# Earlier small loads, an earlier token count, and reordered rows in an attention and expert kernel

## The diff under test

- The condition rows (cond4) and the query bias (bq_row) are loaded before x instead of behind it, each with a semaphore of its own, and the condition transposes and u_col wait for these alone.
- The token count runs on VectorE behind the second z split, its sum over partitions on TensorE ahead of the fourth z tile, and the running counts (rank) behind the third z split; what follows is spread over the first softmax tiles and the value tiles.
- In batches after the first, the three steps of one gate row are placed between value tiles instead of behind the first row tile.
- In the last row tile, two of the three steps of a gate row move behind the probability splits. GpSimd's product for the last expert rows comes one tile earlier, and its gate scatter comes behind the two last row scatters. VectorE's split of weight unit 1 comes behind that of expert 0's rows.

```diff
+            sp.dma_start(cond4[:], A["cond"]).then_inc(ld_cond, 16)
+            sp.dma_start(bq_row[:], A["bq2"]...partition_broadcast(P)).then_inc(ld_bq, 16)
             sp.dma_start(x_in_flat, x_v[0][...]).then_inc(ld_x, 16)
...
-            for dst, src in ((cond4[:], A["cond"]),
-                             (alpha[:], ...), (bq_row[:], ...), ...
+            for dst, src in ((alpha[:], ...), ...
...
-            dve.wait_ge(ld_small, 16 * 6)
+            dve.wait_ge(ld_bq, 16)
             for t in range(DC):
                 op = stt(wk_bq[:, t, :], wk_raw[:, t, :], SCALE, bq_row[:], ...)
...
+            def slots_beside_first_z(c):
+                if c == 1:
+                    count_tokens()
+                elif c == 2:
+                    link(nc.vector.memset(rank[:, :, 0, :], 0.0))
+                    for k in range(1, J):
+                        link(tt(rank[:, :, k, :], rank[:, :, k - 1, :], onehot[:, :, k - 1, :], ALU.add))
+                elif c == 3:
+                    dve.wait_ge(earlier_done, 1)
+                    link(tt(rank[:], rank[:], counts_ps...broadcast_to((P, B, J, E)), ALU.add))
+                    link(nc.vector.tensor_copy(total[:], total_ps))
...
-                    if b == 0 and k0:
-                        slots_beside_z(c)
+                    if b == 0 and k0 == 0:
+                        slots_beside_first_z(c)
...
                             if b == 0:
                                 slots_beside_value(j)
+                            elif j in (1, 3, 5):
+                                row_step(s + 2 - LAG, j // 2)
...
                     elif s == NT - 1:
-                        shifted_rows(L + 3)
+                        row_step(L + 3, 0)
...
                     for g in range(2):
                         p_lo_part(b, i, g)
+                    if s == NT - 1:
+                        row_step(L + 3, 1)
+                        row_step(L + 3, 2)
...
-                    if b == 0 and i == 1:
-                        spare_slots()
...
-                    if i == 0 and s + 2 >= LAG:
-                        shifted_rows(s + 2 - LAG)
...
             row_blocks(0)
-            unit_split(0, 1)
             rows_split(0)
-            for u in range(2, KU):
+            for u in range(1, KU):
                 unit_split(0, u)
...
+                    if last and i == J - 2:
+                        pool.wait_ge(s_done, NT)
+                        settle()
+                        tt(ahead_part, tile(b, j), mk_row[:], ALU.mult).then_inc(part_step, 1)
...
-                    pool.wait_ge(s_done, NT)
-                    settle()
-                    tt(ahead_part, tile(b, query(J - 2)), mk_row[:], ALU.mult).then_inc(part_step, 1)
-                    scatter_gate(L)
                     pool.wait_ge(xk_last, 2)
                     scatter(b, J - 1, query(0))
                     pool.wait_ge(xk_last, 4)
                     scatter(b, J - 2, query(J - 1))
+                    scatter_gate(L)
...
-            pe.wait_ge(ld_small, 16 * 6)
+            pe.wait_ge(ld_cond, 16)
...
+                    if b == 0 and p == 0 and t == DC - 1:
+                        token_counts()
                     pe.wait_ge(out_free, OUT(b, k0 + t) - 1)
...
                 z_tiles(b, 0)
-                if b == 0:
-                    token_counts()
```

More of the change, by code:

```diff
@@ L215, in build @@
         ld_tok, ld_small, ld_brow, ld_wr = (sem(n) for n in ("ld_tok", "ld_small", "ld_brow", "ld_wr"))
+        ld_cond, ld_bq = sem("ld_cond"), sem("ld_bq")
         ld_x1 = [sem(f"ld_x1_{i}") for i in range(2)]
@@ L379, in _ @@
                              ).then_inc(sem_half, 16)
+            sp.dma_start(cond4[:], A["cond"]).then_inc(ld_cond, 16)
+            sp.dma_start(bq_row[:], A["bq2"].rearrange("(a d) -> a d", a=1).partition_broadcast(P)).then_inc(ld_bq, 16)
             sp.dma_start(x_in_flat, x_v[0][:, half(0) * JH * D:(half(0) + 1) * JH * D]).then_inc(ld_x, 16)
@@ L382, in _ @@
                          A["tok"].rearrange("b (p j) -> p b j", p=P)).then_inc(ld_tok, 16)
-            for dst, src in ((cond4[:], A["cond"]),
-                             (alpha[:], A["alpha"].rearrange("(a d) -> a d", a=1).partition_broadcast(P)),
-                             (bq_row[:], A["bq2"].rearrange("(a d) -> a d", a=1).partition_broadcast(P)),
+            for dst, src in ((alpha[:], A["alpha"].rearrange("(a d) -> a d", a=1).partition_broadcast(P)),
                              (bv4[:], A["bv"].rearrange("(a d) -> a d", a=1).partition_broadcast(B)),
@@ L733, in _ @@
             dve.wait_ge(consts_ok, 1)
+            dve.wait_ge(ld_small, 16 * 4)
             link(ts(rest[:], alpha[:], -1.0, 1.0, ALU.mult, ALU.add))
@@ L752, in _, with count_tokens @@
             ts(crow4[:], crow4[:], rest[0:B, :], None, ALU.mult).then_inc(crow_ok, 1)
[L754 to L758, removed]
+            def count_tokens():
+                link(nc.vector.tensor_reduce(tot[:], onehot[:].rearrange("p b j e -> p b e j"), AX.X, ALU.add))
+                link(nc.vector.memset(earlier[:], 0.0))
+                for b in range(1, B):
+                    link(tt(earlier[:, b, :], earlier[:, b - 1, :], tot[:, b - 1, :], ALU.add))
+                tt(earlier[:, B, :], earlier[:, B - 1, :], tot[:, B - 1, :], ALU.add).then_inc(tot_ok, 1)
@@ L760, in over_tokens @@
             def over_tokens(row):
                 return row.unsqueeze(1).broadcast_to((P, NT, E))
[L763 to L766, removed]
             rank_f = rank[:].rearrange("p b j e -> p (b j) e")
[L770 to L775, removed]
+            def slots_beside_first_z(c):
[7 more added lines that the diff above has]
+                    dve.wait_ge(earlier_done, 1)
+                    link(tt(rank[:], rank[:], counts_ps.rearrange("p (b e) -> p b e", b=B).unsqueeze(2).broadcast_to(
+                        (P, B, J, E)), ALU.add))
+                    link(nc.vector.tensor_copy(total[:], total_ps))
@@ L776, in slots_beside_value, with slots_ahead_of_scores, slots_beside_exp @@
+            def slots_ahead_of_scores():
+                link(tt(rank_f, rank_f, oh, ALU.mult))
+                link(ts(filled[:], total[:], float(CAP), None, ALU.min))
+                link(nc.vector.memset(scan[:], 0.0))
+            def slots_beside_exp(i):
+                if i == 0:
                     link(tt(scan[:, 0, 0, PAD:], total[:], filled[:], ALU.subtract))
                     link(ts(scan[:, 0, 1, PAD:], filled[:], -1.0, float(CAP), ALU.mult, ALU.add))
[L778 to L787, removed]
@@ L790, in slots_beside_value @@
                                 scan[:, n % 2, :, PAD - step:PAD + E - step], ALU.add))
[L791 to L808, removed]
+                elif i == 1:
                     link(ts(tok[:], scat_idx[:], 31, None, ALU.bitwise_and))
@@ L813, in slots_beside_z @@
                     link(stt(row_idx[:], e_int[:], -31.0 / 32.0, row_idx[:], ALU.mult, ALU.add))
+                elif i == 2:
                     dve.wait_ge(own_ok, 1)
@@ L816, in slots_beside_z, with slots_beside_value @@
                     nc.vector.tensor_copy(id_keep[:, :, 1].bitcast(F32), keep[:]).then_inc(index_ok, 1)
+            def slots_beside_value(j):
+                free_before = scan[:, 0, 1, PAD - 1:PAD + E - 1]
+                if j == 0:
+                    link(nc.vector.tensor_reduce(pos[:], rank_f, AX.X, ALU.add))
+                elif j == 1:
+                    link(tt(rank_f, oh, over_tokens(scan[:, 0, 0, PAD - 1:PAD + E - 1]), ALU.mult))
+                elif j == 2:
+                    link(nc.vector.tensor_reduce(spare[:], rank_f, AX.X, ALU.add))
+                elif j == 3:
+                    link(stt(spare[:], pos[:], -float(CAP), spare[:], ALU.add, ALU.add))
+                    link(stt(slot[:], e_f[:], float(CAP), pos[:], ALU.mult, ALU.add))
+                elif j == 4:
+                    link(tt(rank_f, spare[:].unsqueeze(2).broadcast_to((P, NT, E)), over_tokens(free_before), ALU.is_ge))
+                elif j == 5:
+                    link(tt(rank_f, rank_f, over_tokens(filled[:]), ALU.mult))
+                    link(ts(keep[:], pos[:], float(CAP), None, ALU.is_lt))
+                elif j == 6:
+                    link(nc.vector.tensor_reduce(diff[:], rank_f, AX.X, ALU.add))
+                    link(tt(spare[:], spare[:], diff[:], ALU.add))
+                elif j == 7:
+                    link(tt(diff[:], slot[:], spare[:], ALU.subtract))
+                    link(tt(diff[:], diff[:], keep[:], ALU.mult))
+                    link(tt(scat_idx[:], diff[:], spare[:], ALU.add))
             def pv_evacuate(b, i):
@@ L850, in p_lo_part, with row_step @@
                    pT_hi[:, JH * g:JH * (g + 1), :].rearrange("p a n -> p (a n)"), p_lo)
-            def shifted_rows(n):
+            def row_step(n, step):
                 b, j = gate_tile(n)
                 k = by_dve(n)
[L855 to L858, removed]
```

(32 more changed lines are left out.)

## The computation

```python
# layer 0: attention over x, less alpha times the attention of the constant condition rows
X1e = broadcast(cond)                      # the same row for every token
V  = concat(X1e, x) @ Wv + bv
A  = softmax((x@Wq2+bq2) @ (x@Wk2+bk2).T / sqrt(D)) - alpha * softmax(A1)   # A1 is constant in a row
x  = x + A @ V
# layer 1: experts chosen by a hash of the token number
xprev = shift(x, first=cond)
xk = x + (xprev - x) * time_maa_k
xr = x + (xprev - x) * time_maa_r
e_idx = token_ids * 5099 % 16
pos   = running count of the token's expert      # slot = e_idx*256 + pos, dropped if pos >= 256
h  = square(relu(expert_in[e] @ w_key[e]))
y  = (h @ w_value[e])[slot]
x  = x + sigmoid(xr @ w_recept.T) * y
```

## Baseline

| what | value |
|---|---|
| median of 3 runs | 1046.91 us (1046.88 to 1047.12) |
| profiled execution | 1048.52 us, span 1046.7 us |
| TensorE (PE) busy | 1023.7 us, 98% |
| VectorE (DVE) busy | 731.3 us, 70% |
| ScalarE (ACT) busy | 549.7 us, 53% |
| GpSimd (POOL) busy | 519.2 us, 50% |
| chain that ended last | PE 76%, DVE 8%, issue 3% |
| PE waits for pT_lo | 1.5 us in 2 waits, the longest 1.1 us, at the end of attention |
| PE waits for v_lo, z_lo | 0.8 us, 0.6 us |
| mean matmul of 512 columns | 0.39 us, the next one starting 0.23 us after it |

### One profiled run, no edit

How to read it: one execution, slowest core, us unless ns; L and a number is a source line. 1 busy time by engine, 2 the same in 40 slices (tenths; PEclk the granted TensorE clock), 3 DMA queues, 4 the chain that set the end, 5 groups by cost and what they waited for, 6 DMA issues and landing times.

```text
span 1046.7 us, 15551 instructions
## 1 busy us (share of the span) xinstructions
PE 1023.7 (98%) x5276; PEld 870.9 (83%) x5276; DVE 731.3 (70%) x933; ACT 549.7 (53%) x964; POOL 519.2 (50%) x422
## 2 busy tenths in 40 slices
PE   7999999999999999999999999999999999999997
PEld 6777888887888887888887887799999999999996
DVE  3696577368576468576458577777888877888873
ACT  3335465336455336455336455466666556666553
POOL 0062456364366374365384577624555544555544
PEclk9999999999999999999999999999999999999999
DMA  6710012501143401143301134699999999999983
GB/s 196 273 56 1 21 61 101 171 21 54 58 182 111 161 28 53 61 172 118 124 24 58 61 126 156 214 273 245 253 237 269 261 248 273 255 245 255 267 226 40
DMA packets 160377, 157.27 MB, mean 150 GB/s; under 512 B 73784, under 2 KB 123448, under 8 KB 158280
## 3 DMA queue, kind: packets, MB, share of 16 engines
q1 hardware_dynamic: 149928, 129.33, 41.0%
q0 software_dynamic: 10400, 27.31, 10.3%
HBM read 115.42 MB, written 41.21 MB: 150 GB/s over the span
## 4 chain that ended last, share of the span: by engine, by line
PE 76%; DVE 8%; issue 3%; DMA 1%; ACT 1%; POOL 0%; SPq 0%; POOLq 0%; DVEq 0%; ACTq 0%
PE ps L1238 25%; PE ps L1240 25%; PE ps L1239 25%; DVE xr_part L865 1%; PE ps L1279 1%; DVE pT_lo L706 1%; DVE ps L843 1%; DVE xr_part L863 1%; DVE prob_t L908 1%; DVE neg_max L903 1%; DVE xrT_lo L706 1%; DVE ps L880 1%; DMA xrow<-xk_slots 0%; DVE x L825 0%; DMA xk_slots<-xk,row_idx 0%
## 5 line engine op out<-in xcount | busy, mean ns | idle before, releaser
L706 DVE TENSOR_TENSOR wu_lo<-w_raw,wu_hi 128x1024 fp32r<-128x1024 f32 x128 | 188.7, 1503 | 26.9 <-ACT wu_hi L521 26.3
L1199 POOL TENSOR_TENSOR h_lo<-hsq,h_hi 128x512 fp32r<-128x512 f32 x64 | 98.3, 1537 | 173.7 <-DVE hsq L1016 173.7
L557 ACT ACTIVATE ps<-prob_t 32x256 f32<-32x256 f32 x368 | 139.3, 379 | 24.0 <-DVE prob_t L908 19.5
L1238 PE MATMUL ps<-xe_hi,wu_hi 128*128 128x256 f32 x512 | 145.7, 285 | 2.3 <-DVE xe_lo L964 2.3
L1239 PE MATMUL ps<-xe_lo,wu_hi 128*128 128x256 f32 x512 | 145.7, 285 | 0.0
L1240 PE MATMUL ps<-xe_hi,wu_lo 128*128 128x256 f32 x512 | 145.6, 284 | 0.0
L521 ACT ACTIVATE wu_hi<-w_raw 128x1024 fp32r<-128x1024 f32 x128 | 129.8, 1048 | 0.0
L591 ACT ACTIVATE prob<-ps,neg_max 128x1024 f32<-128x1024 f32 x32 | 35.7, 1116 | 137.4 <-DVE neg_max L903 137.4
L1238 PE MATMUL ps<-v_hi,pT_hi 128*128 128x512 f32 x256 | 102.1, 399 | 1.7 <-DVE pT_lo L706 1.5
L661 ACT ACTIVATE relu<-ps 128x512 f32<-128x512 f32 x64 | 38.3, 599 | 123.8 <-PE ps L1240 123.8
L1238 PEld LDWEIGHTS ps<-xe_hi,wu_hi 128*128 128x128 f32 x512 | 99.0, 193 | 3.3 <-issue 2.7
(11 more groups left out here) (188 smaller groups left out, 2353.8 us busy)
## 6 DMA issues: line engine op xcount, KB each, us to landing
w_raw<-in_L_cond_w_key SPq DMA_DIRECT2D x64, 512.0 KB, 7.6
w_raw<-in_L_cond_w_value SPq DMA_DIRECT2D x64, 512.0 KB, 5.9
g_row<-gate_slots SPq DMA_DIRECT2D x16, 514.0 KB, 5.7
x_in<-in_x SPq DMA_DIRECT2D x8, 1024.0 KB, 5.2
x<-in_x SPq DMA_DIRECT2D x4, 2048.0 KB, 9.0
out<-x SPq DMA_DIRECT2D x4, 2048.0 KB, 9.6
xrow<-xk_slots SPq DMA_DIRECT2D x64, 128.0 KB, 6.0
gate_rows<-xr SPq DMA_DIRECT2D x25, 256.0 KB, 2.0
```

What stands on the lines that cost most here:

```text
L557: op = nc.scalar.activation(out, in_, ACT.Copy)
L706: tt(out, in_, hi_part.bitcast(F32), ALU.subtract).then_inc(done, 1)
L1199: tt(h_lo[:, 2 * g:2 * g + 2, :].rearrange("p f n -> p (f n)"), hsq[:, g % 2, :], h_hi[:, 2 * g:2 * g + 2, :].rearrange("p f n -> p (f n)" ...
L1238: nc.tensor.matmul(out, l_hi, r_hi, start=start, stop=False)
```

## Forecast, written ahead of the run

The prediction took TensorE, busy 98% of the span, as the bound and summed -3.9 + 1.0 - 4.0 - 1.5 - 0.6 = -9.0 us, giving 1038.0 us, range 1034.5 to 1042.5.

## Measured

Change in run time: -0.82%.

The changed kernel took 1038.65 us (median of 4 runs, 1037.56 to 1039.33) beside 1046.89 us for the kernel before (4 runs). The ratio is 0.9918 with a 95% interval of 0.9895 to 0.9941. The profiled execution took 1038.96 us with a span of 1037.2 us.

The account below looks back on a forecast made before the run.

Parts of the forecast that it names:

- The early condition rows: Start: the 2.5 us wait before the condition transposes goes, and about 1.4 us of slow matmuls behind it; about 3.9 us gained.
- The new wait for the token counts: First batch: counting ends at about 42.3 us, TensorE is ready at 41.28 us; a new wait costing 1.0 us.
- The shorter wait for expert 0's rows: End of attention: the 2.3 us wait for xe_lo nearly goes, with 1.0 us of slow matmuls behind it.
- the tail: End of attention: shorter wait for xe_lo, slow matmuls behind it and waits for pT_lo, together about 4.0 us gained.
- the reordered gate row: End of attention: 1.1 us of TensorE's waits for pT_lo go.
- The gate rows between value tiles: Between batches: gate rows move out of the way of xrT_lo, whose waits are 3.3 us in all; 1.5 us gained.
- The waits of the first batch: Waits of TensorE for v_lo and z_lo: 0.6 us gained.
- the other outcome that the forecast named: Late x, 1.0 us count wait and GpSimd's longer chain keeping the xe_lo wait: about 1046.5 us; within 0.2%: 0.06.
- a late x: Start: x, pushed behind two loads, arrives late by what the first wait gave back.

## Review

### Why the prediction was right, and which of its steps was not

The forecast was 1038.0 us (1034.5 to 1042.5), faster by 9.0 us; the kernel took 1038.65 us. Direction and size were right, but one step failed, and it was luck that two terms that were too small made up for it. The main cause of the gain is two waits of TensorE, which bounds the kernel: the wait for small loads at the start with the slow matmuls behind it, 4.2 us, and the waits for gate rows between batches, 3.25 us.

**The early condition rows (forecast 3.9 us).** Right. From the condition transposes to the transposes of x, TensorE took 7.58 us before and 3.40 us after, 4.18 us less. With the early loads alone the same stretch took 3.41 us, and the kernel was 1.6 to 5.4 us faster (95% interval). Moving 264 KB ahead of x cost nothing here: TensorE did not wait for x in any profiled execution. The timeline of TensorE after the change:

```profile
15.23 0.41 PE L1316 MATMUL ps<-ident,cond 4*128 4x4 f32 x4
15.57 0.50 PE L1260 MATMUL ps<-wkT_hi,wqT_hi 128*128 128x512 f32 x1
...
17.29 0.39 PE L1261 MATMUL ps<-wkT_lo,wqT_hi 128*128 128x512 f32 x1
...
18.43 1.91 PE L1301 MATMUL ps<-ident,x_in 128*128 128x128 f32 x16
```

The matmuls stand 0.23 us apart here. In the profiled execution of the kernel before, the granted clock was 0.50 (1.2 GHz) from 19.5 to 22.9 us, after TensorE had stood still for 2.5 us, and 1.00 (2.4 GHz) on both sides. The two views of granted clock, of the kernel before and of the changed kernel (from:to, its length, then busy times by engine, the clock, DMA share, GB/s):

```profile
15.50:19.50 4.00, 1.45 (x11) 1.09 (x10) 2.06 (x6) 0.95 (x2) 0.00 (x0) 1.00 0.75 292
19.50:22.90 3.40, 3.40 (x10) 2.62 (x9) 1.85 (x7) 0.00 (x0) 0.00 (x0) 0.50 0.06 21
```

```profile
15.00:18.40 3.40, 3.40 (x19) 2.70 (x18) 2.87 (x8) 0.99 (x2) 0.00 (x0) 1.00 0.82 311
```

The clock is the number before the last two; the fall cost about 1.5 us of the 4.18 us, the wait the rest. In none of the seven profiled executions with the early loads did the clock fall at this place.

**The new wait for the token counts (forecast +1.0 us).** Right: TensorE took 1.09 us longer for the last z tile with its neighbours, 0.84 us of it a wait. VectorE after the change:

```profile
34.84 0.75 DVE L845 SCALAR_TENSOR_TENSOR z_lo<-ps,u_col,z_hi 128x512 fp32r<-128x512 f32 x1 [1.28 <-ACT z_hi L522]
35.51 1.03 DVE L757 TENSOR_REDUCE tot<-onehot 128x64 f32<-128x512 f32 x1
...
37.40 0.17 DVE L761 TENSOR_TENSOR earlier<-earlier,tot 128x16 f32<-128x16 f32 x1
```

and TensorE:

```profile
37.63 0.43 PE L1330 MATMUL ps<-tot,upper 128*128 128x64 f32 x2 [0.84 <-DVE earlier L761]
```

The counting of 2.1 us starts only behind the second split and is not done when TensorE ends its third z tile. With TensorE's sum alone put back one z tile later the wait was gone and 1.5 us of the profiled execution came back (1037.24 us, one run), so placing that sum ahead of the fourth z tile cost time and gained nothing that these runs show.

**The shorter wait for expert 0's rows (forecast: 2.3 us of waiting and 1.0 us of slow matmuls gone).** This step failed: the wait of TensorE for these rows (xe_lo) was 2.3 us before and 2.4 us after, and with the 28 matmuls behind it TensorE took 7.96 us instead of 7.77 us. The forecast added up the pieces that leave the chain, a gate scatter and a weight split. GpSimd did get there earlier, by 1.8 us: it issued the last row scatter 6.9 us after VectorE began to take the last attention product before the change, 5.1 us after the change. Neither piece reached TensorE. The chain in the kernel before, and in the changed kernel:

```profile
664.45 3.81 DMA xk_slots<-xk,row_idx
668.28 0.72 SPq L451
```

```profile
650.98 0.64 POOL xk_slots L1122
651.62 1.29 issue
652.91 5.09 DMA xk_slots<-xk,row_idx
658.02 0.72 SPq L452
...
660.71 4.24 DMA xrow<-xk_slots
664.97 1.26 DVE row_t L982
666.25 1.06 ACT xe_hi L522
667.34 1.24 DVE xe_lo L986
```

The scatter that was issued earlier took longer to land: 5.1 us after issue, against 3.8 us before. What holds it is the 2 MB store of x, issued when the last product is done. The row scatters had landed 9.9 us after the issue of that store before the change, 9.4 us after it, and 9.5 us with the old order of the tail. With the store moved behind the row loads the scatter landed in 2.7 us, the wait fell to 0.3 us, and the same matmuls took 4.34 us instead of 7.96 us; 1.5 us of that is a fall of the clock that did not come. In the packet records of the changed kernel the store's 128 packets of 16 KB start between 649.5 and 654.9 us. The packets of the gate scatter ahead of the rows, issued at 648.6 us, start only at 653.9 us, and the first row packets of 4 KB at 655.2 us, 4.3 us after the issue of their scatter; with the store moved they started 2.0 us after it.

The Trainium skill, "DMA: Bandwidth & Descriptors", section on queues, rings and completion order, says that a DMA engine takes turns between the queues it has work for, packet by packet. By that, a scatter would slip in between the store's packets; the packet records of the changed kernel show it starting when they end. In the kernel before they show both: the 64 packets of a gate scatter issued 0.7 us ahead of the store alternate with the store's packets from 659.3 to 661.9 us, and those of the next gate scatter, issued 3.1 us behind the store, start at 665.0 us, with the last of the store's. That the store holds the scatters back is shown by moving it; by what means is open.

The weight split lay beside ScalarE's high half of the same rows (1.06 us), which the low half needs: the chain named VectorE, while ScalarE would have held it as long. With these two parts of the tail put back the wait was 1.8 us and the kernel took 1037.14 us, no slower than with them. Of the whole tail only the reordered gate row paid (forecast 1.1 us): the four matmuls about the wait for pT_lo took 2.31 us before and 0.93 us after the change. With that row alone put back they took 1.56 us, and 1.56 us too with the early loads alone, where the tail is the one before the change, so 0.6 us of the 1.38 us is shown to be its own.

**The gate rows between value tiles (forecast 1.5 us).** Right in mechanism, less than half in size: 3.25 us (1.62, 0.86 and 0.77 us in batches 1 to 3). With these rows alone put back the same three places took 3.26 us more, and the kernel 1042.15 us. The forecast took about half of the waits as removable, and missed that a wait of 1.35 us costs 1.6 us: the first matmul behind it, which no longer overlaps the one ahead, starts 1.5 us later, and the next one 0.33 us behind it instead of 0.23 us. The changed kernel at the same place, without a gap:

```profile
232.61 0.40 PE L1262 MATMUL ps<-xT_hi,z_lo 128*128 128x512 f32 x1
232.84 0.39 PE L1260 MATMUL ps<-wrT_hi,xrT_hi 128*128 128x512 f32 x1
233.07 0.39 PE L1261 MATMUL ps<-wrT_lo,xrT_hi 128*128 128x512 f32 x1
```

**The waits of the first batch (forecast 0.6 us).** Undersized: in the first batch TensorE took 1.27 us less for the first scores and value tiles and 0.67 us less for the tiles behind them, together 1.94 us. The running counts moved from between the value tiles to ahead of the first scores, and became cheap on the way. Three of the additions in the kernel before, beside GpSimd's sums of the values, and all seven in the changed kernel, where GpSimd is idle until 52.9 us:

```profile
60.16 2.90 DVE L780 TENSOR_TENSOR rank<-rank,onehot 128x64 f32<-128x64 f32 x3
```

```profile
38.41 1.78 DVE L776 TENSOR_TENSOR rank<-rank,onehot 128x64 f32<-128x64 f32 x7
```

One addition took 0.97 us there and 0.25 us here. The Trainium skill, "SBUF — State Buffer", section on the two separate sides, says that VectorE and GpSimd share one pair of ports under an exclusive lock, and that a VectorE instruction with two inputs in SBUF waits for the end of a GpSimd instruction that reads SBUF and holds the pair. The trace agrees: GpSimd's sums took 1.3 us each, back to back, around the slow additions. No run separates the cheaper additions from the other moves of VectorE's work in this batch; with TensorE's sum alone put back, the scores and value tiles stayed short (26.36 us).

**The sum.** Too much in the tail (4.0 us forecast; 1.38 us came, less 0.28 us in the last products and 0.19 us about the wait for expert 0's rows) was made up by gate rows (1.75 us more than forecast) and the first batch (1.3 us more). Nothing ties these terms to each other, so that they cancel is luck.

Of the other outcome that the forecast named, 1046.5 us, two conditions of three came true: the wait for the counts, and the wait for xe_lo that stays, held by the store and not by GpSimd's chain. The third, a late x, did not. Its figure does not follow from its conditions either: with the forecast's own terms for the gate rows, the first batch and the wait for pT_lo they give at most about 1045 us.

### What to carry to other kernels

Take a gain on a kernel that TensorE bounds wait by wait, and for each wait ask what comes next if the named piece goes: another engine's piece beside it (here ScalarE's 1.06 us) or a transfer that does not move (here a 2 MB store, whose end set when a small scatter landed). Order transfers by who needs them, not by when their data is ready: small rows ahead of a large load at the start, and a store that nobody awaits behind the scatters and reads at a stage's end. Work of VectorE that reads two tiles in SBUF belongs where GpSimd is idle (0.25 us an addition here, against 0.97 us beside GpSimd's sums).

### What was not expected of the hardware

TensorE's clock at the start of the program rose at another time in every profiled execution, with the same instructions up to there: at 5.8 us (kernel before), 7.2 (changed), 11.2 (early loads alone), 11.3, 10.7, 8.3, 11.9 and 8.5 us in the others. The stretch up to the condition transposes took 12.3 to 14.6 us by that and by when the weights landed, so two executions of like kernels differ by up to 2.4 us before anything that was changed. The stretches have to be compared, not the totals. The Trainium skill, "TensorE: Matmul & The Clock Gate", section "What's actually happening", says that the number of slow matmuls at the start varies from run to run; the eight traces agree.

Standing still did not always lower the clock. Behind the wait for xe_lo the granted clock fell to 0.50 for 3.4 us in the kernel before (wait 2.3 us), the changed kernel (2.4), the early loads alone (2.7) and the counts put back (2.2); it did not after 2.3 us with the gate rows put back, nor after 2.0, 1.8 or 0.3 us. The 27 matmuls behind the wait took 4.6 to 4.7 us with the fall and 3.2 us without it. So a wait of about 2.3 us here costs itself and, in some executions, another 1.4 to 1.5 us; about 1.5 of the 4.2 us of the early loads are of that kind.
